# A 17-tap convolution by a two-level FIR on quads of graphs, with gates two steps behind

### Which function is being tuned?

```python
# x: (32, 256, 128), adj: (32, 256, 256), all float32
def L0(input, adj, weight, bias):                    # graph layer
    d = adj.sum(axis=1) ** (-0.5)
    adj_norm = d[:, :, None] * adj * d[:, None, :]
    return einsum('bnm,bmo->bno', adj_norm, einsum('bnf,fo->bno', input, weight)) + bias

def L1(x, mask, ...):
    xc = transpose(x, (0, 2, 1))
    h = relu(bn1(conv1d(xc, conv1_w, 0)))            # 1 tap
    h = bn2(conv1d(h, conv2_w, 8))                   # 17 taps over 256 nodes, 128 x 128 each
    x_conv = transpose(relu(h + xc), (0, 2, 1))
    s = x @ w_se.T + b_se
    A = exp(-squared_distances(s)) * mask            # mask = adj
    x_nmp = einsum('bnm,bmd->bnd', A, relu(x @ w_msg.T + b_msg))
    gi = concatenate([x_conv, x_nmp], -1) @ w_ih.T + b_ih
    gh = x @ w_hh.T + b_hh
    r = sigmoid(gi_r + gh_r); z = sigmoid(gi_z + gh_z)
    n = tanh(gi_n + r * gh_n)
    return (1 - z) * n + z * x

h = maximum(layernorm(x), 0)
x = x + L0(h, adj, ...)
h = maximum(layernorm(x), 0)
x = x + L1(h, adj, ...)
```

### What was edited?

Steps are counted from 0. Two pairs of graphs form a quad, and a second level of the same scheme is laid over the first: the nodes fall into four phases by their number modulo 4, and a matmul covers 64 nodes of each of four graphs, 256 columns as before. The odd steps hold 3 x 20 = 60 matmuls of the phases' own taps; the even steps, from step 2 on, hold 3 x 21 = 63 of the taps on sums (24 of `own_t` and 39 of `sum`). The gates of pair h-2 run in step h, the output of pair h-3 leaves in step h, so there are 18 steps, of which four are unrolled ahead of the loop and a turn of the loop holds four. POOL makes the sums of the phases (three instructions) in place of one sum and its lo part, and takes both lo parts of the edges where DVE had one. ACT no longer writes `h_shift`, and writes `sums_hi` in place of `cs_hi`. DVE adds `add_h`, `add_own_t`, `add_shared`, `join` and `split_sums` in place of `phase_sums`, `cr` and the second `edges_lo`. Ahead of the first step the aggregation and projection of the second pair are done as well, and the weights are built from differences of differences. `hT` and its parts and the residual rows get four buffers, other tiles share memory, and the PSUM banks are dealt anew.

The diff, cut to its core:

```diff
--- before.py
+++ after.py
-PAD = TAPS // 2
 HALF = (TAPS + 1) // 2
-SHARED = TAPS // 2
-CONV = 3 * (2 * HALF + SHARED)
...
+A0, A1, AT = 5, 5, 4
+S0, S1 = 5, 4
+OWN_CONV, OWN_TS, SHARED_CONV = 3 * 2 * (A0 + A1), 3 * 2 * AT, 3 * (2 * AT + S0 + S1 + AT)
...
-        ps_conv, ps_gin = bank[0], bank[0]
-        ps_u, ps_kT = bank[1], bank[1]
-        ps_kernel, ps_adjT = bank[2:4], bank[2:4]
-        ps_c1, ps_yT, ps_nmp = bank[4], bank[4], bank[4]
-        ps_ms, ps_r = psum[:, 5:7, :], bank[5]
-        ps_hT, ps_ghn = bank[6], bank[6]
-        ps_out, ps_z = bank[7], bank[7]
-        ps_last = (bank[4], bank[6])
-        ps_conv_phases = ps_conv.rearrange("p (f c) -> p f c", f=2)
-        ps_shared = bank[1][:, 0:N]
+        ps_own = bank[0:2]
+        ps_sum, ps_sum_t = bank[0], bank[1][:, 0:N]
+        ps_own_t, ps_nmp = bank[2], bank[2]
+        ps_u, ps_out, ps_ghn, ps_gin = bank[3], bank[3], bank[3], bank[3]
+        ps_u1, ps_out1 = bank[0], bank[1]
+        ps_ms = psum[:, 4:6, :]
+        ps_kernel, ps_adjT = bank[4:6], bank[4:6]
+        ps_kT, ps_hT, ps_z = bank[6], bank[6], bank[6]
+        ps_c1, ps_yT, ps_r = bank[7], bank[7], bank[7]
+        ps_last = bank[4:6]
...
+            for h in range(4):
+                step(h, h % 4)
+            steady = (PAIRS - 2 - 4) // 4 * 4
+            with eng.Fori(4, 1 + steady, 4) as i:
+                for d in range(4):
+                    step(i + d, d)
+            for h in range(4 + steady, PAIRS + LAG):
+                step(h, h % 4)
...
+            def own_conv(h, a, b):
+                k = 0
+                for p in range(2):
+                    for part in range(3):
+                        for z in range(2):
+                            for t in range(A0):
+                                if a <= k < b:
+                                    if k == 0:
+                                        pe.wait_ge(c1_hi_ready, h + 1)
+                                        if exists(h - 3):
+                                            pe.wait_ge(shared_ready, h - 1)
+                                        if is_first(h - 1):
+                                            pe.wait_ge(own_hi, 2)
+                                    if k == A0 + A1 and is_first(h - 1):
+                                        pe.wait_ge(own_lo, 2)
+                                    if k == 2 * (A0 + A1):
+                                        pe.wait_ge(c1_lo_ready, h + 1)
+                                    last = pe.matmul(
+                                        ps_own[p][:, z * N:(z + 1) * N].rearrange("p (g j) -> p g j", g=4),
+                                        w(w_lo if part == 1 else w_hi, OWN + ((z * 2 + p) * A0 + t) * P),
+                                        c1_parts[part == 2][:, p + 2 * z, :, t:t + QPH],
+                                        start=part == 0 and z == 0 and t == 0, stop=part == 2 and t == A0 - 1,
+                                        skip_group_check=True)
+                                    if part == 2 and z == 1 and t == A0 - 1:
+                                        last.then_inc(own_done, 1)
+                                k += 1
+            def shared_conv(h, a, b):
+                k = 0
+                for out, at, signal, taps_of in ((ps_own_t[:, 0:N], OWN_T, 0, AT), (ps_own_t[:, N:COLS], OWN_T + AT * P, 1, AT),
+                                                 (ps_sum_t, SUM_T, 4, AT),
+                                                 (ps_sum[:, 0:N], SUM, 2, S0), (ps_sum[:, N:COLS], SUM + S0 * P, 3, S1)):
+                    for part in range(3):
+                        for t in range(taps_of):
+                            if a <= k < b:
+                                if k == 0:
+                                    pe.wait_ge(sums_hi_ready, h)
+                                    pe.wait_ge(sums_lo_ready, h)
+                                    pe.wait_ge(nmp_lo_ready, h)
+                                    if is_first(h - 2):
+                                        pe.wait_ge(rest_hi, 3)
+                                        pe.wait_ge(rest_lo, 3)
+                                if k == OWN_TS:
+                                    pe.wait_ge(own_added, h)
+                                last = pe.matmul(out.rearrange("p (g j) -> p g j", g=4),
+                                                 w(w_lo if part == 1 else w_hi, at + t * P),
+                                                 sums_parts[part == 2][:, signal, :, t:t + QPH],
+                                                 start=part == 0 and t == 0, stop=part == 2 and t == taps_of - 1)
+                                if k == OWN_TS - 1:
+                                    last.then_inc(own_t_done, 2)
+                                if k == OWN_TS + 3 * AT - 1:
+                                    last.then_inc(shared_t_done, 2)
+                                if k == SHARED_CONV - 1:
+                                    last.then_inc(conv_done, 2)
+                            k += 1
...
+            project(0, ps_out, uT_early)
+            keep_busy(12)
+            aggregate(1, 1, ps_u1)
+            project(1, ps_out1, uT_early)
+            keep_busy(6)
...
+            def step(h, d):
+                q = d % 2
+                r, z, g = 0, P, 2 * P
+                n = h - 2
+                hp = (hT_hi[:, (d + 2) % 4], hT_lo[:, (d + 2) % 4])
+                cp, mp = (xc_hi[:], xc_lo[:]), (nmp_hi[q][:], nmp_lo[q][:])
+                def conv(a, b):
+                    if q == 1 and exists(h):
+                        own_conv(h, a, min(b, OWN_CONV))
+                    if q == 0 and exists(n):
+                        shared_conv(h, a, min(b, SHARED_CONV))
+                if is_first(h):
+                    message_inputs(h, d)
+                    first_conv(h, d)
+                    transpose_h(h + 1)
+                elif exists(h):
+                    if exists(h - 3):
+                        pe.wait_ge(tanh_r_ready, h - 2)
+                    first_conv(h, d)
+                    if exists(h + 1):
+                        pe.wait_ge(adjT_copied, TILES * (h + 2))
+                    message_inputs(h, d)
+                if exists(h - 3):
+                    pe.wait_ge(n_in_ready, h - 2)
+                if exists(h + 1) and not is_first(h):
+                    aggregate(h + 1, 1 - q)
+                conv(0, 12)
+                if exists(h):
+                    if exists(h - 3):
+                        pe.wait_ge(tanh_z_ready, h - 2)
+                    if is_first(h):
+                        pe.wait_ge(hT_ready, h + 2)
+                    transpose_k(h)
+                if exists(h):
+                    pe.wait_ge(c1_ready, h + 1)
+                if exists(h - 3):
+                    pe.wait_ge(tanh_r_ready, h - 2)
+                    transpose_y(h - 3)
+                if exists(h + 1) and not is_first(h):
+                    project(h + 1)
+                conv(12, 20)
+                if exists(h):
+                    pe.wait_ge(msg_b_ready, h + 1)
+                    distances(h)
+                conv(20, 38)
+                if exists(h + 2):
+                    pe.wait_ge(kern_ready, 2 * (h + 1))
+                    transpose_adj(h + 2, q)
+                conv(38, SHARED_CONV)
+                if exists(n):
+                    if exists(h + 1):
+                        pe.wait_ge(x1_ready, h + 2)
+                    if is_first(n):
+                        pe.wait_ge(gates_lo, 1)
+                    product(ps_ghn, weight(WHH + g), hp, True, True).then_inc(ghn_done, 1)
+                    if exists(h - 3):
+                        pe.wait_ge(out_ready, h - 2)
+                    pe.wait_ge(nmp_lo_ready, n + 1)
+                    product(ps_r, weight(WHH + r), hp, True, False)
+                    product(ps_r, weight(WIH + 3 * P + r), mp, False, False)
+                    pe.wait_ge(half_ghn_ready, n + 1)
+                    product(ps_gin, weight(WIH + 3 * P + g), mp, True, False)
+                if exists(h + 1) and not is_first(h):
+                    transpose_h(h + 1)
+                if exists(h):
+                    if q == 0 and exists(n):
+                        pe.wait_ge(own_t_added, h)
+                    messages(h)
+                if exists(n):
+                    if exists(h + 1):
+                        pe.wait_ge(hT_ready, h + 2)
+                    product(ps_z, weight(WHH + z), hp, True, False)
+                    product(ps_z, weight(WIH + 3 * P + z), mp, False, False).then_inc(nmp_used, 1)
+                    pe.wait_ge(xc_hi_ready, n + 1)
+                    pe.wait_ge(xc_lo_ready, n + 1)
+                    product(ps_r, weight(WIH + r), cp, False, True).then_inc(r_done, 1)
+                    product(ps_gin, weight(WIH + g), cp, False, True).then_inc(gin_done, 1)
+                    product(ps_z, weight(WIH + z), cp, False, True).then_inc(z_done, 1)
...
```

(192 more changed lines are left out.)

549 lines of the change are left out of this document (204 added, 345 removed).

### What does the profiler show before the change?

One profiled execution on the slowest core, in us unless ns is written; L12 is line 12 of the kernel. 1 busy time (PEld: TensorE's weight loads), 2 busy tenths in 40 slices (PEclk: granted clock), 3 DMA queues, 4 the chain that ended last, 5 costly groups with the idle time before them and its releaser, 6 DMA issues.

```text
span 419.9 us, 8165 instructions
## 1 busy us (share of the span) xinstructions
PE 397.8 (95%) x2732; PEld 366.8 (87%) x2732; DVE 285.4 (68%) x813; ACT 248.3 (59%) x565; POOL 192.8 (46%) x220
## 2 busy tenths in 40 slices
PE   6499899999999999999999999999999999999892
PEld 5389699898989999898989989898999989898791
DVE  3469677584948668594957758594866859484644
ACT  2464665557567565747666565756756564763621
POOL 1625734454454544554463445545454455442310
PEclk9699999999999999999999999999999999999997
DMA  6602003030300203030110303030020300000000
GB/s 191 229 2 75 2 2 101 2 100 2 97 3 17 82 0 100 0 100 0 54 45 0 100 0 100 0 97 2 22 78 0 100 0 27 2 27 0 27 0 27
DMA packets 26927, 19.02 MB, mean 45 GB/s; under 512 B 1440, under 2 KB 26656, under 8 KB 26784
## 3 DMA queue, kind: packets, MB, share of 16 engines
q1 hardware_dynamic: 26096, 18.55, 14.6%
q10 hardware_dynamic: 816, 0.27, 0.3%
HBM read 14.62 MB, written 4.19 MB: 45 GB/s over the span
## 4 chain that ended last, share of the span: by engine, by line
PE 85%; DVE 6%; POOL 3%; issue 2%; DMA 2%; ACT 1%; ACTq 0%; POOLq 0%; DVEq 0%
PE psum L403 33%; PE psum L301 10%; PE psum L303 10%; PE psum L302 10%; PE psum L324 6%; PE psum L360 3%; PE psum L333 3%; PE psum L314 3%; PE psum L339 2%; PE psum L424 2%; DMA bse<-in_bse 2%; PE psum L345 1%; DVE w_lo L778 1%; PE psum L414 1%; POOL rstd L908 1%
## 5 line engine op out<-in xcount | busy, mean ns | idle before, releaser
L955 POOL TENSOR_TENSOR h_minus_n<-hT,n_gate 128x512 f32<-128x512 f32 x15 | 19.0, 1268 | 57.4 <-ACT n_gate L578 57.4
L632 ACT ACTIVATE edges_hi<-edges 128x512 fp32r<-128x512 f32 x32 | 20.2, 633 | 37.3 <-DVE edges L809 37.3
L403 PE MATMUL psum<-c_lo,w_hi 128*128 128x256 f32 x288 | 41.2, 287 | 0.5 <-POOL c_lo L963 0.5
L403 PE MATMUL psum<-c_hi,w_hi 128*128 128x256 f32 x288 | 40.1, 292 | 1.1 <-ACT c_hi L606 1.1
L403 PEld LDWEIGHTS psum<-c_hi,w_hi 128*128 128x128 f32 x288 | 36.7, 189 | 2.1 <-ACT c_hi L606 1.3
L403 PEld LDWEIGHTS psum<-c_lo,w_hi 128*128 128x128 f32 x288 | 36.8, 189 | 0.8 <-POOL c_lo L963 0.8
L403 PE MATMUL psum<-c_hi,w_lo 128*128 128x256 f32 x288 | 37.2, 282 | 0.0
L963 POOL TENSOR_TENSOR c_lo<-c,c_hi 128x512 fp32r<-128x512 f32 x16 | 19.7, 1228 | 37.2 <-DVE yT L796 35.3
L975 POOL TENSOR_TENSOR edges_lo<-edges,edges_hi 128x512 fp32r<-128x512 f32 x16 | 26.5, 1654 | 22.1 <-DVE xn L701 19.5
L324 PE MATMUL psum<-adjT,h 128*128 128x256 f32 x128 | 31.9, 394 | 4.7 <-ACT h L558 4.7
L858 DVE SCALAR_TENSOR_TENSOR rg<-tanh_r,half_ghn 128x512 f32<-128x512 f32 x16 | 11.1, 693 | 36.9 <-ACT tanh_r L645 36.9
(11 more groups left out here) (140 smaller groups left out, 1175.1 us busy)
## 6 DMA issues: line engine op xcount, KB each, us to landing
ADJ<-in_adj SPq DMA_DIRECT2D x32, 256.0 KB, 3.0
X<-in_x SPq DMA_DIRECT2D x15, 256.0 KB, 3.7
out_y<-OUT SPq DMA_DIRECT2D x15, 256.0 KB, 2.3
taps<-in_w SPq DMA_DIRECT2D x1, 1088.0 KB, 9.3
w_f<-in_wih SPq DMA_DIRECT2D x1, 384.0 KB, 7.3
X<-in_x ACTq DMA_DIRECT2D x1, 256.0 KB, 4.1
out_y<-OUT SPq DMA_DIRECT2D x2, 128.0 KB, 2.6
w_f<-in_whh SPq DMA_DIRECT2D x1, 192.0 KB, 7.3
```

The source lines that it names most:

```text
L403: last = pe.matmul(out.rearrange("p (b n) -> p b n", b=2), w(w_lo if part == 2 else w_hi, at), right, start=k in (0, 6 * HALF), stop=k in ...
L632: act.activation(edges_hi[:, b], edges[:, b], ACT.Copy).then_inc(edges_hi_ready, 1)
L955: pool.tensor_tensor(h_minus_n[:], hT[q][:], n_gate[:], ALU.subtract).then_inc(hn_ready, 1)
```

### What were the times without the change?

| | value |
|---|---|
| median of 3 runs (lowest, highest) | 420.73 us (420.66, 422.01) |
| the profiled execution | 421.77 us, its span 419.9 us |
| mean granted TensorE clock | 0.986 |
| busy: PE | 397.8 us (95%), 2732 matmuls |
| busy: DVE | 285.4 us (68%) |
| busy: ACT | 248.3 us (59%) |
| busy: POOL | 192.8 us (46%) |
| the chain that ended last | PE 85%, DVE 6%, POOL 3%, issue 2%, DMA 2%, ACT 1% |
| busy from 160 to 360 us of the span | PE 199.83, DVE 142.45, ACT 125.46, POOL 98.15 us |

### What happened to the run time?

Change in run time: +10.9%.

| | before | after |
|---|---|---|
| median | 421.31 us (4 runs, 420.66 to 422.01) | 467.1 us (4 runs, 466.37 to 467.82) |
| ratio, 95% interval | | 1.1086 [1.1057, 1.1116] |
| the profiled execution's span | 419.9 us | 464.5 us |
| mean granted TensorE clock | 0.986 | 0.929 |
| busy: PE / DVE / ACT / POOL | 397.8 / 285.4 / 248.3 / 192.8 us | 390.7 / 336.0 / 248.4 / 242.9 us |

What follows compares the result with a forecast made beforehand. TensorE was taken to bound the kernel from the second step on. The terms, 68 + 14 x 22.8 + 38, gave 425 us; weighing in the 414 us rival, the forecast was 424 us, between 412 and 434 us.

Steps and rivals of the forecast that it cites:

- the sum of the parts: Whole kernel: 68 us to the third step, 14 steps of 22.8 us and 38 us of end make 425 us.
- 68 us to the third step: Front of the kernel: the third step starts at 68 us, 10 us earlier than in the kernel before.
- 14 steps of 22.8 us: Steps from the third on: 21.97 us with TensorE full, plus a stall of 0.6 to 1.0 us, about 22.8 us each.
- 38 us for the end: From the start of the fifteenth gates' step: 17.6 us, 10 us to the last reset gate, 10 us after it; before, 31 us.
- A step was to need 16.5 matmuls less: Convolution on TensorE: two pairs need 123 matmuls where one needed 78, saving 1.98 us a step if TensorE stays full.
- The rows were to come 17.4 us into a step: TensorE's transpose: rows ready at 17.4 us, asked for at 16.4 to 16.8 us, a stall of 0.6 to 1.0 us.
- the rival of 414 us: Splits and sums fit, TensorE stays full at 21.97 us a step: 68 + 308 + 38 us; faster had chance 0.33.
- The shorter steps and the earlier start were to pay for the ends.: Whole kernel: steps of 22.8 us against 23.95 us and a start 10 us earlier, against an end of 38 us against 31 us.

### Why was the prediction wrong?

The forecast was 424 us, within 412 to 434 us, 3 us slower than the kernel before; measured were 467.1 us, 46 us slower. The direction came out, but not on the balance that was drawn up for it. The step that failed is the sum of the parts: 68 us to the third step, 14 steps of 22.8 us and 38 us for the end. In the span of 464.5 us these measured 79.8 us, 24.56 us a step and 40.9 us, so 24.6 us of the error stand in the steps, 11.8 us at the front and 2.9 us at the end. Behind it stand a saving on TensorE that the old step could not give, and durations of VectorE and GpSimd added up as if each ran alone.

The main cause of the measured outcome, against the kernel before, is the lag. Gates two steps behind make 18 steps of 16. The two steps added at the end cost 32.3 us (from the message inputs of step 15 to the end 62.6 us in place of 30.3 us), and the two steps at the front, which now have little for TensorE (27.6 us busy in place of 48.5 us), still take 50.5 us. With only 12 of the 16 pairs in both kernels the gap was 43.4 us in place of 45.8 us, and the end took 62.7 us in place of 28.9 us, so most of it does not grow with the steps between. Those cost the rest, about 10 us: 13 of them took 320.7 us in place of 310.8 us. That the lag makes this gap is read from the two traces; no run kept the quads and took the lag away.

Point by point:

- **A step was to need 16.5 matmuls less, so 1.98 us less, if TensorE stays full.** This rested on the chain of waits, which stayed on PE in the steps, and took TensorE as the one limit of the old step. It was one of two. The normalised rows of the next pair, which TensorE transposes in each step, stand at the end of a chain over DVE and POOL that begins with the step's message inputs. In a middle step they were ready 0.15 us ahead of the transpose. With the same number of matmuls left out of the old kernel it took 421.09 us, as before. So fewer matmuls alone had nothing to win; the chain to the rows had to become shorter as well, and the change put more work on it.
- **The rows were to come 17.4 us into a step and TensorE to ask for them at 16.4 to 16.8 us, so a step was put at 22.8 us.** The mechanism was right, its size was not. From message inputs to message inputs a step measured 24.67 us. In an odd step that starts at 253.8 us the rows were ready at 273.2 us, 19.4 us in, and TensorE asked at 271.3 us, 17.5 us in. DVE's timeline there, then PE's:

```profile
272.05 1.12 DVE L795 TENSOR_SCALAR xn<-RES,mean,rstd 128x128 f32<-128x128 f32 x4 [0.31 <-POOL rstd L1090]
```

```profile
273.22 0.66 PE L365 MATMUL psum<-ident,xn 128*128 128x128 f32 x4 [1.91 <-DVE xn L795]
```

The wait was put at 0.6 to 1.0 us a step; over the 13 steps it was 18.7 us, 1.4 us each. Three of the steps were 1.5 us longer still, with TensorE's granted clock down to about 0.5 for a while behind the wait, which the sum did not have. Durations of DVE and POOL had been added up as if each engine had been alone. VectorE was given 0.9 us more in odd steps for all its new work; the join alone took 2.2 us there, where it takes 1.1 us undisturbed, and the two masks took 2.0 us beside POOL's sums and 1.3 us where those were cut. With DVE's additions cut the kernel took 446.3 us, with POOL's cut as well 436.3 us and 22.54 us a step.
- The same 22.54 us is the size of a step with TensorE full. The forecast had 21.97 us for it, so the rival of 414 us had a step 0.6 us too short. Convolution matmuls take 0.123 us (10 in 1.23 us) where 0.120 us was taken, which is 0.2 us of it.
- **The third step was to start at 68 us, 10 us earlier than before.** It started at 79.8 us, 11.8 us later than that. Here too engines in each other's way were left out. POOL's `hT_lo` took 5.6 us beside DVE's splits of the weights, and without the lo parts of the weights the third step came 5.4 us earlier and the kernel took 457.5 us. TensorE also waited in step 0, 4.0 us for the lo part of the rows and 6.6 us for the lo part of the edges; what these two waits cost was not tested, so a part of the 11.8 us stays open.
- **From the start of the step with the fifteenth pair's gates to the end it was to take 38 us.** It was 40.9 us (423.6 to 464.5 us), close. The granted clock was 0.91 in that step and 0.73 in the last, with waits of TensorE for the output of 1.9 and 4.6 us.
- **The shorter steps and the earlier start were to pay for the ends.** 13 steps, each 1.15 us shorter than before, were worth 15 us in the sum, and the front 10 us. The front gave nothing back, and the steps took 9.9 us more in place of less. Even the kernel with both engines' additions cut, whose 13 steps took 17.7 us less than before, still needed 14.7 us more than the kernel before.

Two of these points rest on VectorE and GpSimd holding each other up. The Trainium skill, page "GPSIMD Engine Reference", section "Specifications", says that GpSimd shares its SBUF interfaces with VectorE, with contention for VectorE instructions that have two SBUF inputs. The trace agrees: the join has two inputs in SBUF and took 2.23 us beside a GpSimd instruction and 1.08 us without one.

### What carries over to other kernels?

A busy share near 100% and a chain that stays on one engine don't show that it is the only limit: look how long before use each input of that engine is ready, in the step before the change, and ask whether the other engines could follow a shorter step. Leaving the saved work out of the old kernel measures in one run what the saving alone can win: here nothing, 421.09 us.

A longer pipeline pays at the end for each step of lag, here 32.3 us for two steps, two thirds of two full ones. It gets that back at the front only if nothing else holds the first steps: here TensorE's busy time in the first two fell from 48.5 to 27.6 us, and they still took 50.5 us. With 16 steps, two more are up to 12.5% before anything is saved.

Don't add up durations of VectorE and GpSimd as if each ran alone: one instruction took 1.08 us here without the other engine and 2.23 us beside it. Take durations from a place where both run.

### What did the runs show of the hardware?

- VectorE and GpSimd held each other up, in both directions. A lo part of 512 columns on GpSimd takes 1.29 us alone and took 5.60 us beside four VectorE splits of 4.6 us together; a VectorE instruction of 16 columns takes 0.19 us alone and took 1.29 us beside a GpSimd one of 1.54 us.
- TensorE's granted clock fell after a wait of 1.9 us, and not each time. In step 7 of the changed kernel the clock was 0.52 over 3.5 us soon after it, the level of 1.2 GHz, and that step took 26.3 us in place of the 24.8 us of step 5, whose wait was the same 1.9 us. Steps 3 and 11, behind waits of 1.8 and 2.1 us, are as long, 26.2 and 26.5 us, and their clock was down to 0.50 as well. The view by window of that place in step 7:

```profile
221.00:224.00 3.00, 1.10 (x9) 0.97 (x9) 2.69 (x7) 0.27 (x1) 1.69 (x2) 1.00 0.00 0
224.00:227.50 3.50, 3.50 (x15) 3.11 (x14) 1.69 (x3) 2.39 (x6) 3.29 (x6) 0.52 0.01 2
```

The Trainium skill, page "TensorE: Matmul & The Clock Gate", section "Part 1: The HAM clock gate", says that a gate gives TensorE either 1.2 or 2.4 GHz by how busy it has been. The 0.52 in this window agrees with the lower one.
